# Roots as powers on GpSimd, w1 rounded in two halves, signs on ScalarE, w2's sums on VectorE

### What is the reference?

```python
x = x + tanh(g_xattn[0]) * L0_xattn(layernorm(x), ctx, ctx, ...)   # 16 heads of 16, rms norm of q and k, rope, causal softmax
x = x + tanh(g_ffn[0])   * L0_ffn(layernorm(x), w1, b1, w2, b2)
x = x + tanh(g_xattn[1]) * L1_xattn(layernorm(x), ctx, ...)        # 16 heads of 128, low-rank queries
x = x + tanh(g_ffn[1])   * L1_ffn(layernorm(x), ...)               # 64 experts, top 8, and a shared one

def layernorm(x):      return (x - mean(x)) / sqrt(var(x) + 1e-5)
def rms_norm(x, w):    return x * rsqrt(mean(x * x) + 1e-5) * w
def act_quant(x):      s = 127 / max(max|x|, 1e-5);  return clip(round(x * s), -128, 127) / s
def weight_quant(w):   s = 1 / max(mean|w|, 1e-5);   return clip(round(w * s), -1, 1) / s
def bitlinear(x, w, b): return act_quant(x) @ weight_quant(w).T + b
def L0_ffn(x, w1, b1, w2, b2):
    return bitlinear(gelu(bitlinear(x, w1, b1)), w2, b2)           # 256 -> 1024 -> 256
```

### What was edited?

The roots (two of the first norms, and those of the second, third and fourth normalisation) become powers of -0.5 or 0.5 on GpSimd, in its program order, and VectorE's reciprocals go. GpSimd rounds w1 in two halves by one multiply and add each, and ScalarE's Sign makes the ternary values. The absolute sums over w2 go from ScalarE to VectorE. Folds, their banks and the fillers are shared out anew. Cut to its core:

```diff
-FOLDED = {"set 1": 1, "set 2": 2, "set 3": 3, "set 4": 4, "norm": 8, "h1": 11, "turned": 12, "y": 16}
+FOLDED = {"set 1": 1, "set 2": 2, "set 3": 4, "set 4": 5, "norm": 9, "h1": 12, "turned": 13, "y": 16}
-FOLD_BANK = (7, 7, 7, 3, 7, 4, 5, 3, 7, 6, 3, 1, 7, 6, 3, 1)
-FOLD_BY_DVE = (7, 8, 9, 13, 15)
-WARM = {"start": 24, "attn": 3, "norm": 1, "gelu": 4, "y": 5, "router": 10}
+FOLD_BANK = (7, 7, 7, 3, 4, 7, 5, 3, 4, 7, 6, 3, 1, 7, 6, 3)
+FOLD_BY_DVE = (7, 8, 9, 10, 13, 15)
+WARM = {"start": 24, "scores": 4, "attn": 3, "norm": 1, "gelu": 4, "y": 1, "router": 10}
...
 GpSimd:
+            own(nc.gpsimd.memset(halves[:, 0:2], -0.5))
+            own(nc.gpsimd.memset(halves[:, 2:3], 0.5))
...
-            g.wait_ge(k_root, 1)
+            g.wait_ge(k_var, 1)
+            own(nc.gpsimd.tensor_tensor(rk[:, 1:], rkr[:, 1:], halves[:, 0:2], ALU.pow))
             own(nc.gpsimd.tensor_tensor(kn[:], ctx_sb[:], rk[:, 1:].unsqueeze(2).broadcast_to([P, KT, DC]), ALU.mult))
+            g.wait_ge(a_var, 1)
+            nc.gpsimd.tensor_tensor(rk[:, 0:1], rkr[:, 0:1], halves[:, 0:1], ALU.pow).then_inc(a_root, 1)
...
             g.wait_ge(w_scale_ready, 1)
-            w1_cols = w_raw[:, 0]
-            own(nc.gpsimd.tensor_scalar(w1_cols, w1_cols, w_scale[:, 0:1], -1.0, ALU.mult, ALU.max))
-            own(nc.gpsimd.tensor_scalar(w1_cols, w1_cols, 1.0, ROUND, ALU.min, ALU.add))
-            nc.gpsimd.tensor_scalar(ternary[:, 0:KD * HID], w1_cols, -ROUND, None, ALU.add).then_inc(wq_ready, 1)
+            for n in range(KD):
+                cols = w_raw[:, 0, n * HID:(n + 1) * HID]
+                nc.gpsimd.tensor_scalar(cols, cols, w_scale[:, 0:1], ROUND, ALU.mult, ALU.add).then_inc(w_rounded, 1)
             g.wait_ge(par2_in, 16)
             g.wait_ge(tg_ready, 1)
             own(nc.gpsimd.tensor_tensor(b2_gain[:], param("b2"), tg[:, 2:3].broadcast_to([P, D]), ALU.mult))
+            g.wait_ge(b_var, 1)
+            own(nc.gpsimd.tensor_tensor(guard[:], var_eps[:], halves[:, 2:3], ALU.pow))
+            own(nc.gpsimd.tensor_scalar(guard[:], guard[:], TINY / 127.0, None, ALU.mult))
+            nc.gpsimd.tensor_tensor(rstd[:], var_eps[:], halves[:, 0:1], ALU.pow).then_inc(b_root, 1)
             g.wait_ge(w_scale_ready, 2)
             nc.gpsimd.tensor_scalar(w_raw[:, 1], w_raw[:, 1], w_scale[:, 1:2], ROUND, ALU.mult, ALU.add).then_inc(w_rounded, 1)
...
+            g.wait_ge(c_var, 1)
+            nc.gpsimd.tensor_tensor(rstd[:], var_eps[:], halves[:, 0:1], ALU.pow).then_inc(c_root, 1)
...
             for n in range(HP - 2, 2 * AHEAD):
                 low_of_half(n)
+            g.wait_ge(d_var, 1)
+            nc.gpsimd.tensor_tensor(rstd[:], var_eps[:], halves[:, 0:1], ALU.pow).then_inc(d_root, 1)
...
 ScalarE (all Sqrts and their table loads go; the tables are warmed with Exp, Gelu and Exp again):
-            absolutes(2)
-            absolutes(3)
+            def signs(n, rounded, lo, hi):
+                act.wait_ge(w_rounded, rounded)
+                return nc.scalar.activation(ternary[:, n * KD * HID + lo:n * KD * HID + hi], w_raw[:, n, lo:hi], ACT.Sign,
+                                            bias=unround[:])
+            act.wait_ge(unround_ready, 1)
+            signs(0, 1, 0, HID)
+            signs(0, 2, HID, KD * HID).then_inc(wq_ready, 1)
             copy_folds("set 4")
-            warm(ACT.Sqrt)
-            act.wait_ge(b_var, 1)
-            nc.scalar.activation(guard[:], var_eps[:], ACT.Sqrt, scale=(TINY / 127.0) ** 2)
-            root(act, b_var, b_root)
+            warm(ACT.Gelu)
             copy_folds("norm")
...
 TensorE:
             scores(0)
+            keep_clock(WARM["scores"], bank[7])
             scores(1)
...
             last.then_inc(wout_done, 1)
+            weight_sum(1)
             folds("norm")
             pe.wait_ge(oT_sb, 2)
-            weight_sum(1)
...
 VectorE:
         def normalised(own, dve, root_ready, done):
             dve.wait_ge(root_ready, 1)
-            own(nc.vector.reciprocal(rstd[:], rstd[:]))
...
+            def w2_absolutes(n):
+                dve.wait_ge(w2_in, 16)
+                nc.vector.tensor_reduce(w_abs[:, 2 + n:3 + n], w_raw[:, 1, n * HID:(n + 1) * HID], AX.X, ALU.add,
+                                        apply_absolute_value=True).then_inc(w_abs_dve, 1)
...
+            w2_absolutes(0)
             normalise_sets(1)
+            w2_absolutes(1)
             dve.wait_ge(wout_done, 1)
...
             own(nc.vector.tensor_scalar(step[:], maxc[:], 1.0 / 127.0, guard[:], ALU.mult, ALU.max))
-            nc.vector.reciprocal(rstd[:], rstd[:])
```

More of the change, by code:

```diff
@@ L263, in flamingo_core @@
         ones = sb("ones", [P, P])
+        halves = sb("halves", [P, 3])
         table_warm = sb("table_warm", [P, 8])
@@ L400, in flamingo_core @@
         ones_ready, tg_ready = sem("ones_ready"), sem("tg_ready")
-        k_var, k_root, a_var, a_root, strips_zero, v_ready = (
-            sem(n) for n in ("k_var", "k_root", "a_var", "a_root", "strips_zero", "v_ready"))
+        k_var, a_var, a_root, strips_zero, v_ready = (
+            sem(n) for n in ("k_var", "a_var", "a_root", "strips_zero", "v_ready"))
         kr_ready, q_ready, kT_ready, keysT_sb, qT_ready, qT_sb_dve, qT_sb_act = (
@@ L408, in flamingo_core @@
         oT_sb, wout_done, x1_done = (sem(n) for n in ("oT_sb", "wout_done", "x1_done"))
-        w_abs_done, w_sum_ready, w_scale_ready, w_rounded, unround_ready, wq_ready, x_biased_ready = (
-            sem(n) for n in ("w_abs_done", "w_sum_ready", "w_scale_ready", "w_rounded", "unround_ready", "wq_ready",
+        w_abs_act, w_abs_dve, w_sum_ready, w_scale_ready, w_rounded, unround_ready, wq_ready, x_biased_ready = (
+            sem(n) for n in ("w_abs_act", "w_abs_dve", "w_sum_ready", "w_scale_ready", "w_rounded", "unround_ready", "wq_ready",
                              "x_biased_ready"))
@@ L555, in _ @@
                 low_of_half(n)
-        def root(act, var_ready, root_ready):
-            act.wait_ge(var_ready, 1)
-            nc.scalar.activation(rstd[:], var_eps[:], ACT.Sqrt).then_inc(root_ready, 1)
+            g.wait_ge(d_var, 1)
+            nc.gpsimd.tensor_tensor(rstd[:], var_eps[:], halves[:, 0:1], ALU.pow).then_inc(d_root, 1)
         warmed = []
@@ L595, in _ @@
             act.wait_ge(ones_ready, 2)
-            warm(ACT.Sqrt)
[L597 to L601, removed]
+            warm(ACT.Exp)
             act.wait_ge(par_in, 16)
@@ L632, in absolutes @@
             def absolutes(n):
-                act.wait_ge((w1_in, w2_in)[n // 2], 16)
+                act.wait_ge(w1_in, 16)
                 spare = qk[:, HP // 2:].rearrange("p h c -> p (h c)")[:, 0:HID]
                 if n > 0:
[L637 to L640, removed]
+                    act.wait_ge(w_abs_act, n)
+                nc.scalar.activation(spare, w_raw[:, 0, n * HID:(n + 1) * HID], ACT.Abs, accum_out=w_abs[:, n:n + 1]
+                                     ).then_inc(w_abs_act, 1)
             for s in range(SETS + 1):
@@ L650, in _ @@
                     copy_folds(f"set {s - 1}")
-            absolutes(2)
-            absolutes(3)
+            def signs(n, rounded, lo, hi):
[5 more added lines that the diff above has]
+            signs(0, 2, HID, KD * HID).then_inc(wq_ready, 1)
             copy_folds("set 4")
-            warm(ACT.Sqrt)
-            act.wait_ge(b_var, 1)
-            nc.scalar.activation(guard[:], var_eps[:], ACT.Sqrt, scale=(TINY / 127.0) ** 2)
-            root(act, b_var, b_root)
+            warm(ACT.Gelu)
             copy_folds("norm")
-            warm(ACT.Gelu)
             for n in range(2):
@@ L662, in _ @@
                 nc.scalar.activation(hid[:, n], pre[:, n], ACT.Gelu).then_inc(gelu_done, 1)
-            act.wait_ge(unround_ready, 1)
-            act.wait_ge(w_rounded, 1)
-            nc.scalar.activation(ternary[:, KD * HID:], w_raw[:, 1], ACT.Sign, bias=unround[:]).then_inc(wq_ready, 1)
+            signs(1, KD + 1, 0, KD * HID).then_inc(wq_ready, 1)
             act.wait_ge(hT_turned, 2)
             nc.scalar.activation(hqT[:, 1], bank[5], ACT.Copy, bias=-ROUND).then_inc(hqT_act, 1)
-            warm(ACT.Sqrt)
+            warm(ACT.Exp)
             copy_folds("h1")
@@ L672, in _ @@
             nc.scalar.copy(keys_c[:], bank[5][:, 0:T]).then_inc(keys_c_sb, 1)
-            root(act, c_var, c_root)
             copy_folds("y")
-            warm(ACT.Exp)
             def exps_c(p):
@@ L734, in _ @@
                         split_high(*divmod(n, 2))
-            warm(ACT.Sqrt)
-            root(act, d_var, d_root)
-            warm(ACT.Exp)
             act.wait_ge(hTd_sb, 1)
@@ L805, in folds @@
                     pe.wait_ge(fold_in[p], 16)
-                    if FOLD_BANK[n] == 3:
+                    if FOLD_BANK[n] in (2, 3):
                         pe.wait_ge(negmax_ready, QH)
@@ L895, in weight_sum @@
                 pe.wait_ge(ones_ready, 2)
-                pe.wait_ge(w_abs_done, 2 * n + 2)
```

(7 more changed lines are left out.)

### Where does the old version spend its time?

How to read it: one execution, slowest core, us unless ns; L and a number is a source line. 1 busy time by engine, 2 the same in 40 slices (tenths; PEclk the granted TensorE clock), 3 DMA queues, 4 the chain that set the end, 5 groups by cost and what they waited for, 6 DMA issues and landing times.

```text
span 154.9 us, 2656 instructions; the slowest of 8 cores (153.5 to 154.9 us)
## 1 busy us (share of the span) xinstructions
PE 134.3 (87%) x908; PEld 100.4 (65%) x912; DVE 91.2 (59%) x227; ACT 81.5 (53%) x183; POOL 51.5 (33%) x60
## 2 busy tenths in 40 slices
PE   6977999950139997799999999999799999999993
PEld 2335579630017665677888788794577888888881
DVE  0847654699509442357566467444564787878721
ACT  3418984970008383054553623477747776766430
POOL 4370005999999000226524654039100000000000
PEclk9997899998555999999999999999999999999999
DMA  4899999999999999999620541000000000000000
GB/s 83 203 326 325 305 324 329 325 326 306 340 332 342 335 321 311 342 349 335 222 110 0 203 144 63 2 0 4 0 0 0 2 4 0 0 0 0 0 0 34
DMA packets 6476, 25.74 MB, mean 166 GB/s; under 512 B 1088, under 2 KB 1600, under 8 KB 6208
## 3 DMA queue, kind: packets, MB, share of 16 engines
q1 hardware_dynamic: 6048, 25.35, 50.3%
q10 hardware_dynamic: 416, 0.23, 0.9%
HBM read 25.45 MB, written 0.13 MB: 165 GB/s over the span
## 4 chain that ended last, share of the span: by engine, by line
PE 76%; POOL 13%; DVE 5%; ACT 3%; issue 2%; POOLq 0%; DVEq 0%
PE pair_bank L1124 15%; PE pair_bank L1149 9%; PE pair_bank L999 8%; PE pair_bank L825 6%; PE pair_bank L1060 5%; POOL w_raw L512 5%; POOL w_raw L513 5%; PE pair_bank L987 4%; PE pair_bank L1020 4%; POOL ternary L514 3%; PE pair_bank L780 3%; PE pair_bank L1034 3%; PE pair_bank L1078 3%; PE pair_bank L1044 2%; PE pair_bank L1138 2%; PE pair_bank L789 2%
## 5 line engine op out<-in xcount | busy, mean ns | idle before, releaser
L549 POOL TENSOR_TENSOR own_cos<-own_cos,partner_sin 128x384 f32<-128x384 f32 x7 | 7.0, 996 | 29.2 <-DVE partner_sin L1329 29.2
L825 PE MATMUL pair_bank<-filler 128*128 128x512 bf16 x43 | 12.9, 452 | 1.7 <-POOL filler L472 1.3
L999 PE MATMUL pair_bank<-q_heads,query_raw 128*96 128x128 f32 (+2 forms) x80 | 13.0, 291 | 1.4 <-DVE partner_sin L1329 0.9
L999 PEld LDWEIGHTS pair_bank<-q_heads,query_raw 128*96 128x96 f32 (+2 forms) x80 | 9.0, 146 | 5.5 <-issue 2.2
L1395 DVE TENSOR_TENSOR act_u<-silu,pair_bank 128x256 f32<-128x256 f32 x16 | 6.7, 421 | 9.4 <-ACT silu L751 9.4
L512 POOL TENSOR_SCALAR w_raw<-w_raw,w_scale 128x2048 f32<-128x2048 f32 x1 | 7.2, 7170 | 14.2 <-DVE w_scale L1247 14.2
L386 POOL TENSOR_TENSOR own_low<-own_quads,w_high 128x256 fp32r<-128x256 f32 x12 | 8.4, 725 | 8.6 <-ACT w_high L723 8.6
L568 ACT ACT_TABLE_LOAD x8 | 10.3, 1283 | 1.9 <-issue 1.7
L825 PEld LDWEIGHTS pair_bank<-filler 128*128 128x128 bf16 x47 | 5.2, 116 | 8.6 <-issue 4.3
L683 ACT ACTIVATE probs_all<-pair_bank,lneg 128x256 f32<-128x256 f32 x16 | 6.7, 471 | 7.2 <-DVE lneg L1337 7.2
L1324 DVE TENSOR_TENSOR own_cos<-pair_bank,c_sb 128x384 f32<-128x384 f32 x8 | 4.5, 558 | 10.1 <-PE pair_bank L999 10.1
(11 more groups left out here) (227 smaller groups left out, 347.3 us busy)
## 6 DMA issues: line engine op xcount, KB each, us to landing
fold_raw<-fold_w SPq DMA_DIRECT2D x8, 576.0 KB, 17.7
fold_raw<-experts SPq DMA_DIRECT2D x6, 768.0 KB, 17.4
query_raw<-query_w SPq DMA_DIRECT2D x8, 448.0 KB, 20.2
own_quads<-experts SPq DMA_DIRECT2D x4, 768.0 KB, 19.9
query_raw<-experts SPq DMA_DIRECT2D x4, 768.0 KB, 5.4
w_raw<-w SPq DMA_DIRECT2D x2, 1024.0 KB, 10.7
w_raw<-experts SPq DMA_DIRECT2D x2, 768.0 KB, 10.5
par<-params SPq DMA_DIRECT2D x1, 640.0 KB, 24.2
```

What stands on the lines that cost most here:

```text
L549: nc.gpsimd.tensor_tensor(own_cos[p % 2][:], own_cos[p % 2][:], partner_sin[p % 2][:], ALU.add).then_inc(roped, 1)
L825: nc.tensor.matmul(free_bank, filler[:, 0:P], filler[:], start=True, stop=True)
L999: last = nc.tensor.matmul(bank[2][lo:hi, f * P:(f + 1) * P], w[:, at:at + hi - lo], q[:, j], start=True, stop=True)
```

### What were the times without the change?

| | |
|---|---|
| time, median of three runs | 156.56 us |
| the profiled execution's own time | 156.97 us |
| its span on the slowest core (all cores 153.5 to 154.9) | 154.9 us |
| TensorE matmul, weight load: busy | 134.3 us (87%), 100.4 us (65%) |
| VectorE, ScalarE, GpSimd: busy | 91.2 (59%), 81.5 (53%), 51.5 us (33%) |
| chain that ended last, by engine | TensorE 76%, GpSimd 13%, VectorE 5%, ScalarE 3% |
| mean granted TensorE clock, all cores | 0.934 to 0.955 |

### What was predicted before the run?

GpSimd's rounding of w1 was taken as the bound, then its second normalisation's root behind the late parameters. Gains of 5.3 + 1.4 - 0.4 + 0.5 = 6.8 us gave 149.8 us, range 147.6 to 152.4.

### Did it help?

Faster: a run takes 4.6% less time than it did.

The changed kernel takes 149.24 us, the median of four runs (148.99 to 150.18), against 156.57 in the same series: a ratio of 0.9544, 95% interval 0.95 to 0.9587. That is 7.3 us faster; 149.8 was forecast, 147.6 to 152.4. The profiled execution spans 147.5 us on its slowest core, 144.9 to 147.5 over all.

A forecast was written before the change was run, and what follows sets the result against it.

The forecast's parts named there:

- The old bound: Before the first feed-forward matmul: GpSimd's three passes rounding w1 end at 44.88 us, matmul at 45.01; the change removes this.
- The new bound: Second normalisation's root on GpSimd, behind b2_gain and the late parameters landing at 35.8 us; matmul at 39.7.
- the half clock: TensorE's halved clock from 45 to 51 us: expected to stay for the most part; otherwise another 1.5 to 2 us go.
- the first term: Up to the first feed-forward matmul: start at 39.7 us against 45.0, a gain of 5.3.
- The later terms: After the first feed-forward matmul: fillers and fold before the next transposes give about 1.4 us; last root costs some 0.4.
- The last root: Last normalisation: costs some 0.4 us, GpSimd subtracting until 108.97 while the variance stands at 108.43.
- The 0.5 us allowed for its easing: The 0.5 us added to the summed gain for the half clock on TensorE partly going.
- The strongest way to the other side: GpSimd's powers: 2.3 us each rather than 0.4, four in line eating 7.6 us, time 157.4; slower given 0.03.

### Why was the prediction right?

**The main cause.** GpSimd's rounding of w1 bounded the first feed-forward matmul: three passes of 19.7 us, now two half passes of 2.2. Two of the three had a max or a min, and such an operation is over three times as slow there as multiply and add. Shown both ways: with the new rounding and ScalarE's Signs alone in the old kernel the time fell from 156.5 to 145.09 us, and with the clip by max and min put back into the changed kernel it rose from 149.24 to 155.66. The third old pass, a plain add of 5.4 us, was not put back alone.

**The old bound, and that it goes: right.** The prediction priced the two new half passes by an old row of the same form (multiply and add over all of w2, 1.97 us) and had w1 rounded at 27.1; it was 26.9. The operations of a row belong to its price, engine and size alone do not give it: the old passes over as many elements on the same engine took 7.2, 7.1 and 5.4 us.

**The new bound: right.** The prediction put the new bound at the second normalisation's root, which stands in GpSimd's program behind b2_gain and its wait for the late parameters. With the powers moved ahead of that wait the kernel took 146.42 us, so their place was worth 2.8, and the half clock went with it.

**The size of the first term: too small.** Forecast was a first matmul at 39.7 us, a gain of 5.3; it came at 38.16, a gain of 6.85. The parameters landed at 33.8 instead of 35.8: their transfer was issued 0.4 us earlier and took 22.6 us instead of the 24.2 that the prediction read on one core, the longest of the eight in that execution (22.2 to 24.2). Against it, the powers' group took 1.6 us with its waits (estimated 1.1): a power on one column takes 0.55 to 0.57 us.

**The later terms.** Fewer fillers and a fold moved ahead gave the 1.4 us forecast at the third step's transposes, but 0.4 went at the heads, which now wait for VectorE to copy a fold out of their bank (0.34 us, behind the copy of the normalised rows); the forecast left this out. With the former shares alone put back the time was 149.91, not to be told from 149.24, while the stretch from the hidden rows' transposes was 1.4 us longer up to the third step's transposes and 1.0 up to its heads. The last root cost 0.6 (forecast 0.4): GpSimd's subtractions end at 101.19, the variance stands at 100.64, and the power comes on top. The half clock stayed, as forecast for the most part: 0.55 granted from 38 to 45 us on the slowest core, close to the level of 1.2 GHz, after TensorE had waited 3.5 us for the rounded rows. The 0.5 us allowed for its easing was not there (6.85 us gained before that stretch, 6.78 after it). So the forecast came within 0.6 us partly by luck: a first term 1.5 too small stood against terms that were 0.5, 0.4 and 0.2 too favourable.

**What the range hid.** The change is a gain of 11.4 us and a loss of 5.9 in one: with all five roots back on ScalarE it took 143.37. Of the 5.9 the place behind the late parameters is 2.8. For the rest the traces show 0.9 us for the second normalisation's powers themselves (from the variance to the rounded rows 2.36 us with the powers ahead of the wait, 1.41 with Sqrts), 0.1 for the third root and 0.6 for the fourth; 1.4 is left. Up to about 1 us of that lies in a single core: with the powers ahead the core that set the time spanned over 1 us more than most others, at a granted clock of 0.987 or 0.988 where they had 0.997 to 1.0, while with the roots back all cores had 0.999 or 1.0 in three of four executions. Where in the execution that core's clock fell is not shown. Within the 2.8 lies the half clock: with the roots back TensorE has work up to the rounded rows, the clock stays at 1.00, the first layer's four matmuls take 1.04 us instead of 1.89, and the stretch from them to the hidden rows' transposes 4.87 instead of 6.85. The 1.5 to 2 us that the prediction would add if the half clock went are thus there, on the slowest core. The prediction saw the root's place as the new bound and did not ask what the change would be worth without it.

**The strongest way to the other side** was a power of 2.3 us on GpSimd, which would have eaten the whole gain. It takes 0.55.

The remaining 1.7 us, from 145.09 with the rounding alone to 143.37 with the roots back, are the new shares of folds and fillers, the fillers among the scores and w2's sums on VectorE together; no run took them apart. The traces put 1.6 us between the first feed-forward matmul and the third step's heads (12.77 against 11.21), where the shares differ.

The Trainium skill's "ScalarE: Activation LUTs", section "Rules for kernel authors", calls ScalarE the only option for a square root. GpSimd's power does it, so there are two; but by the rows here ScalarE's 0.20 us plus VectorE's reciprocal of 0.16 is the shorter of the two.

### What carries over to other kernels?

When a pass is bound by an engine, look in the trace for a row of the same engine and size with other operations: here multiply and add cost under a third of a pass with max or min, and a Sign on another engine did the clip. A short operation moved to an idle engine inherits that engine's program order, so put it ahead of any wait that its consumer does not need, or leave it where it was. Of a change in several parts, time the parts: its best one alone beat the whole by 4 us, and the whole without its worst part by 6.

### What did the runs show of the hardware?

GpSimd's price depends on the operation: over 128x1024 f32 multiply and add took 1.1 us, multiply and max 3.7, min and add 3.6; over 128x2048 an add with bf16 output took 5.4. Whether the last is due to the type was not tried. A power took 0.55 us on 128x1 and 0.71 on 128x2.

VectorE was held up by GpSimd's long passes; on all eight cores of the kernel before, the two held operations took 1.42 to 1.43 and 6.18 to 6.19 us. Its timeline in the kernel before:

```profile
30.95 1.42 DVE L1265 TENSOR_SCALAR xn<-x_sb,mv 128x256 f32<-128x256 f32 x1
32.40 0.42 DVE L1266 TENSOR_REDUCE maxc<-xn 128x1 f32<-128x256 f32 x1
...
33.37 6.18 DVE L1272 TENSOR_SCALAR a_rnd<-xn,ascale 128x256 f32<-128x256 f32 x1
```

and after:

```profile
31.35 0.34 DVE L1270 TENSOR_SCALAR xn<-x_sb,mv 128x256 f32<-128x256 f32 x1
...
36.60 0.35 DVE L1276 TENSOR_SCALAR a_rnd<-xn,ascale 128x256 f32<-128x256 f32 x1
```

Both held instructions ended within 0.2 us after the end of a GpSimd pass (32.23 and 39.40), while the reduction between them took its usual 0.42 us in the middle of one. With the clip put back, the first was held again, 0.94 us, up to the end of a half pass at 32.45. The Trainium skill's "GPSIMD Engine Reference", section "Specifications", says that GpSimd shares its SBUF interfaces with VectorE and names VectorE's instructions in a 2-port mode or with two SBUF inputs as those that contend. The traces agree in that the multiply and add takes 0.35 us alone and 6.18 beside a pass; in which mode it ran they don't show. In the kernel before it cost nothing, because w1 came later still.

TensorE's granted clock over the first 24 us was 0.86 to 0.93 on the eight cores of the kernel before and 1.00 on all eight of the changed kernel, which has four fillers between the first scores. With the former shares put back, and no such fillers, it was 0.86 to 0.93 again; the fillers were not tried alone.
